# A language-model tower on one core: full-height last products, one normalisation pass less, an order for each engine, and hinted loops

**Trace summary.** How to read it: one execution, slowest core, us unless ns; L and a number is a source line. 1 busy time by engine, 2 the same in 40 slices (tenths; PEclk the granted TensorE clock), 3 DMA queues, 4 the chain that set the end, 5 groups by cost and what they waited for, 6 DMA issues and landing times.

```text
span 4579.6 us, 98679 instructions
## 1 busy us (share of the span) xinstructions
PE 4315.4 (94%) x38260; PEld 3475.1 (76%) x38260; DVE 2122.3 (46%) x5107; ACT 1991.9 (43%) x2522; POOL 967.4 (21%) x887
## 2 busy tenths in 40 slices
PE   5799999999999999999999999999999999999998
PEld 4687777777777777777777777777777777777777
DVE  4444444444444444544444444444444445444441
ACT  1344444444444444444444444444444444444442
POOL 1211222211222121222121222112221212221211
PEclk9799999999999999999999999999999999999999
DMA  3000000000000000000000000000000000000000
GB/s 86 5 8 7 3 8 8 8 8 4 5 8 8 8 8 2 7 8 8 8 8 1 8 8 8 8 5 5 8 8 8 8 2 7 8 8 8 8 1 8
DMA packets 40357, 40.90 MB, mean 9 GB/s; under 512 B 12064, under 2 KB 36512, under 8 KB 39968
## 3 DMA queue, kind: packets, MB, share of 16 engines
q1 hardware_dynamic: 33824, 22.03, 1.7%
q0 software_dynamic: 6144, 12.59, 1.0%
HBM read 22.02 MB, written 12.58 MB: 8 GB/s over the span
## 4 chain that ended last, share of the span: by engine, by line
PE 80%; DVE 8%; issue 8%; ACT 2%; POOL 1%; SPq 0%; DMA 0%; DVEq 0%; ACTq 0%; POOLq 0%
PE db L1067 26%; PE u L871 6%; PE att L989 5%; PE u L875 5%; PE u L872 5%; PE u L879 5%; PE att L964 4%; PE ob L1001 4%; PE u L889 4%; DVE top L711 3%; PE ob L1007 2%; PE ob L975 2%; PE att L911 2%; PE att L917 1%; ACT prob L532 1%
## 5 line engine op out<-in xcount | busy, mean ns | idle before, releaser
L1067 PE MATMUL db<-w,hid 128*128 128x192 f32 x7680 | 1387.8, 331 | 36.7 <-DVE xf L769 29.5
L1067 PEld LDWEIGHTS db<-w,hid 128*128 128x128 f32 x7680 | 1239.5, 190 | 119.7 <-DVE xf L769 48.7
L557 ACT ACTIVATE hid<-u,b 128x512 f32<-128x512 f32 x960 | 660.5, 688 | 1413.4 <-PE u L889 775.8
L711 DVE TENSOR_REDUCE top<-att 128x12 f32<-128x1536 f32 x256 | 450.0, 1758 | 231.9 <-PE att L964 231.9
L776 DVE SCALAR_TENSOR_TENSOR xf<-db,comb,xf 128x192 f32<-128x192 f32 x512 | 213.9, 418 | 706.1 <-PE db L1067 701.7
L871 PE MATMUL u<-fa,w_hi 128*128 128x512 f32 x960 | 478.5, 498 | 63.7 <-issue 63.0
L532 ACT ACTIVATE prob<-att 128x1536 f32<-128x1536 f32 x256 | 371.9, 1453 | 246.8 <-PE att L989 245.7
L494 POOL TENSOR_TENSOR xf<-xf,eb 128x192 f32<-128x192 f32 x128 | 75.6, 591 | 1636.5 <-DVE xf L776 1636.5
L875 PE MATMUL u<-fa,w_hi 128*128 128x512 f32 x960 | 397.9, 415 | 0.1
L879 PE MATMUL u<-fa,w_tail 128*128 128x512 f32 x960 | 396.9, 413 | 0.0
L872 PE MATMUL u<-fa,w_lo 128*128 128x512 f32 x960 | 396.6, 413 | 0.0
(11 more groups left out here) (186 smaller groups left out, 6814.2 us busy)
## 6 DMA issues: line engine op xcount, KB each, us to landing
out<-xf SPq DMA_DIRECT2D x128, 96.0 KB, 1.6
w<-in_exp_w SPq DMA_DIRECT2D x4, 576.0 KB, 10.0
emb<-in_table,idx POOLq DMA_INDIRECT x128, 2.7
hid<-in_exp_w SPq DMA_DIRECT2D x4, 384.0 KB, 4.4
hid<-in_exp_w SPq DMA_DIRECT2D x8, 192.0 KB, 4.6
w<-in_mlp_w SPq DMA_DIRECT2D x1, 576.0 KB, 8.1
idx<-in_ids SPq DMA_DIRECT2D x32, 2.0 KB, 1.6
hid<-in_qk_w SPq DMA_DIRECT2D x2, 192.0 KB, 5.2
```

What stands on the lines that cost most here:

```text
L557: act.activation(hid[:, b % 2, i, :], U[u % 2][:, :], ACT.Gelu, bias=b1[:, b, i:i + 1]).then_inc(gelu_done, 1)
L711: dve.tensor_reduce(top[:, i % 2, :, :].rearrange("p c (j r) -> p j c r", j=J)[:, :, :, D], A[:, :, 0:CW].rearrange("p j (c n) -> p j c n" ...
L1067: mm = pe.matmul(dst, hid[:, b % 2, m, tok], w2[b][:, m, :], start=(m == 0), stop=(m == MH - 1))
```

**Old kernel.**

- time, median of 3 runs: 4581.19 us (4579.38 to 4582.93)
- profiled execution: time: 4581.38 us
- profiled execution: span: 4579.6 us
- TensorE busy: 4315.4 us (94%), 38260 products
- VectorE, ScalarE, GpSimd busy: 2122.3, 1991.9, 967.4 us
- mean granted TensorE clock: 0.973 of full speed
- 250 to 4430 us: TensorE busy: 4010.64 of 4180 us, granted clock 0.98

**Task.**

```python
h = where(x == 0, 0, take(W.T, x))
h = h + attn(_layernorm(h), L0_attn_*)           # 12 heads, width 16
z = _layernorm(h)                                # h is kept for the last sum
y = _ln(z, ln1_g, ln1_b); z = z + attn(y, in_w, in_b, out_w, out_b)
z = z + gelu(z @ mlp_w1 + mlp_b1) @ mlp_w2 + mlp_b2
xm = _ln(z, ln2_g, ln2_b)
comb = softmax(top2(xm @ gate_w.T + gate_b))     # over NEXP = 4
out = h + z + sum_e comb_e * (gelu(xm @ exp_w1[e] + exp_b1[e]) @ exp_w2[e] + exp_b2[e])
```

**Patch.** The fifth product of `up` and `qk` takes all 128 rows, with the tail's remainder always in the upper partitions, and follows the other four of its own block. The second attention computes its scale factors from the first statistics: one power of var + eps for the residual that is kept, and one of var (1 + eps) + eps squared for both normalisations at once; VectorE normalises into `nx` from `r1` directly and writes the kept residual later, in a step of its own. Each engine gets its own interleaving string. The loop is made by `nc.Fori` for one engine with `hint_back_edge=True`.

```diff
-        steps += [("stats", L, 0)] + ([("renorm", L, 0)] if L else []) + [("norm", L, 0), ("turn", L, 0)]
+        steps += [("stats", L, 0), ("norm", L, 0), ("turn", L, 0)] + ([("keep", L, 0)] if L else [])
...
-ORDER = "AFFFFFAFFFAFAFFAFAAAAFAFFFFFAFFAFAFFAAFAFFAAFAAFFAFAFFAFFAFFAAFAFFAFAFFAFAAAAAFAFFAFAFAFFAAFFFAFAAAAFAFAFAFFAFAFAFAFF"
+PE_ORDER = "FAFFFFFFAFAFAFAFAAAFFAFFFFAFFFAFAFFAFFAAFFAFFAAFAFAFAFFAFAFAFAAFFAFAAAFAAAFAAFAFAFFFAFAFFAAFFAFAAFAAFAFAFAFAFFFAAFFFA"
+ACT_ORDER = "FAFAFFFFFFFFAFAFAAFAFFAAFFFAFAFAFFFFAAAAFAAFFAFFFAFFAAFAFFAFFFAAAAAFAAFAAFAFAFFFFFAAAFAFAFAAAFFAFAAFAAAFFAAFFAFAFFFFF"
+DVE_ORDER = "FAFFFAFFFFAFAFFFAFAAFFAAFFAFAFAAAFFFFFAAAFFFAFAFFFFAAFFAAFAFFAAAFAAAFFAAFAAAFFAFAAFFFFAFFAAFAAFAFAFAFFAAFAFFAFAFAFAFF"
+POOL_ORDER = "AFFFFFAAAAFFFAFAAAFAFFFAAAFAFFAAFAFAAFAFAAFAFAFFAFAAFFAFAFAFAFFAFFFFFAFFAFAFFAAFFFFAAAAAFAFFFAAFFFFFAAFFAAAFAFAFAFFF"
...
-            with eng.Fori(2, groups) as g:
+            with nc.Fori(2, groups, engines=[eng.engine], hint_back_edge=True) as g:
                 both(g, g - 1)
...
-                        rstd(g, stats_ready, a_mv, a_ve, ve_ready, a_rs, rstd_ready, 2, nx_ready, 1)
-                elif step == "renorm":
-                    rstd(g, stats_ready, a_mv, a_ve, ve_ready, a_rs, rstd_ready, 3, x1_ready, 1)
+                        pool.tensor_scalar(a_ve[:, 0, :], a_mv[:, :, 1], EPS, None, ALU.add)
+                        pool.tensor_scalar(a_ve[:, 1, :], a_mv[:, :, 1], 1.0 + EPS, EPS * EPS, ALU.mult,
+                                           ALU.add).then_inc(ve_ready, 1)
+                        pool.wait_ge(ve_ready, count(ve_ready, g, 2))
+                        pool.tensor_tensor(out=a_rs[:, :, :], in0=a_ve[:, :, :], in1=mhalf[:, :, :],
+                                           op=ALU.pow).then_inc(rstd_ready, 1)
...
-                elif step == "renorm":
-                    normalise(g, r0, r1, a_mv, a_rs, rstd_ready, 2, x1_ready)
-                    dve.wait_ge(x1_ready, count(x1_ready, g, 1))
-                    statistics(g, r0, a_bn, bn_ready, a_mv, stats_ready, 3)
+                elif step == "keep":
+                    normalise(g, r0, r1, a_mv, a_rs[:, 0, :], rstd_ready, 2, x1_ready)
...
-                    normalise(g, nx, r0 if L else emb, a_mv, a_rs, rstd_ready, 1 if L == 0 else 3, nx_ready)
+                    normalise(g, nx, r1 if L else emb, a_mv, a_rs[:, L, :], rstd_ready, L + 1, nx_ready)
...
+            def weights_first(dst, w, c, x, parts=None):
+                cols = slice(c * P, (c + 1) * P)
...
+                pe.matmul(dst, w.hi[:, cols], x[0][:, :], start=True, stop=False)
+                pe.matmul(dst, w.lo[:, cols], x[0][:, :], start=False, stop=False)
...
+                pe.matmul(dst, w.hi[:, cols], x[1][:, :], start=False, stop=False)
...
+                pe.matmul(dst, w.tail[:, cols], x[2][:, :], start=False, stop=False)
...
+                return pe.matmul(dst, w.tail[:, cols], x[3][:, :], start=False, stop=True)
...
-                        low_tail(U[0][:, :], w1[b], i, fa, False, True).then_inc(up_done, 1)
-                        low_tail(U[1][:, :], w1[b], i + 1, fa, True, False)
-                    else:
-                        four_products(U[1][:, :], w1[b], i, fa, False, True).then_inc(up_done, 1)
+                    weights_first(U[u % 2][:, :], w1[b], i, fa, parts).then_inc(up_done, 1)
```

More of the change, by code:

```diff
@@ L63 @@
 FFN = ffn_steps()
[L66 to L72, removed]
-ORDER = "AFFFFFAFFFAFAFFAFAAAAFAFFFFFAFFAFAFFAAFAFFAAFAAFFAFAFFAFFAFFAAFAFFAFAFFAFAAAAAFAFFAFAFAFFAAFFFAFAAAAFAFAFAFFAFAFAFAFF"
+PE_ORDER = "FAFFFFFFAFAFAFAFAAAFFAFFFFAFFFAFAFFAFFAAFFAFFAAFAFAFAFFAFAFAFAAFFAFAAAFAAAFAAFAFAFFFAFAFFAAFFAFAAFAAFAFAFAFAFFFAAFFFA"
+ACT_ORDER = "FAFAFFFFFFFFAFAFAAFAFFAAFFFAFAFAFFFFAAAAFAAFFAFFFAFFAAFAFFAFFFAAAAAFAAFAAFAFAFFFFFAAAFAFAFAAAFFAFAAFAAAFFAAFFAFAFFFFF"
+DVE_ORDER = "FAFFFAFFFFAFAFFFAFAAFFAAFFAFAFAAAFFFFFAAAFFFAFAFFFFAAFFAAFAFFAAAFAAAFFAAFAAAFFAFAAFFFFAFFAAFAAFAFAFAFFAAFAFFAFAFAFAFF"
+POOL_ORDER = "AFFFFFAAAAFFFAFAAAFAFFFAAAFAFFAAFAFAAFAFAAFAFAFFAFAAFFAFAFAFAFFAFFFFFAFFAFAFFAAFFFFAAAAAFAFFFAAFFFFFAAFFAAAFAFFAFAFFF"
+assert all(o.count("A") == len(ATT) and o.count("F") == len(FFN) for o in (PE_ORDER, ACT_ORDER, DVE_ORDER, POOL_ORDER))
 def tower(nc, x_ids, W, qk_w, v_w, qk_b, v_b, out_w, out_b, ln1_g, ln1_b, mlp_w1, mlp_b1, mlp_w2, mlp_b2,
@@ L147, in tower @@
         before = sb("before", [P, NEXP, NEXP])
-        mhalf = sb("mhalf", [P, T])
+        mhalf = sb("mhalf", [P, 2, T])
         idx = sb("idx", [P, T], I32)
@@ L167, in tower @@
         a_mv = sb("a_mv", [P, T, 2])
-        a_ve = sb("a_ve", [P, T])
-        a_rs = sb("a_rs", [P, T])
+        a_ve = sb("a_ve", [P, 2, T])
+        a_rs = sb("a_rs", [P, 2, T])
         xf = sb("xf", [P, T, E])
@@ L211, in tower @@
         h0_ready = sem("h0_ready", 1)
[L212 to L215, removed]
+        bn_ready = sem("bn_ready", 2)
+        stats_ready = sem("stats_ready", 2)
+        ve_ready = sem("ve_ready", 2)
+        rstd_ready = sem("rstd_ready", 2)
         x1_ready = sem("x1_ready", 1)
@@ L365, in count_in, with drive @@
             return sum(32 if pieces[j][0] == "tail" else 16 for j in range(i % STAGES, i + 1, STAGES))
-        def drive(eng, attention, feed_forward):
-            order = merged_order()
+        def drive(eng, attention, feed_forward, order):
             for step in ATT:
@@ L399, in _ @@
                 const(pool.memset(t[:, :], 0.0), False)
-            const(pool.memset(mhalf[:, :], -0.5), False)
+            const(pool.memset(mhalf[:, :, :], -0.5), False)
             const(pool.memset(ident[:, :], 0.0), False)
@@ L418, in _ @@
                                      base=D - 1, pattern=[[SR, J]], channel_multiplier=-1))
-            pool.memset(a_ve[:, :], 0.0).then_inc(const_ready, 1)
+            pool.memset(a_ve[:, :, :], 0.0).then_inc(const_ready, 1)
             def rstd(g, stats, mv, ve, ve_sem, rs, rs_sem, n, last_sem, last_n):
@@ L430, in rstd @@
                     pool.wait_ge(last_sem, count(last_sem, g, last_n))
-                pool.tensor_tensor(out=rs[:, :], in0=ve[:, :], in1=mhalf[:, :], op=ALU.pow).then_inc(rs_sem, 1)
+                pool.tensor_tensor(out=rs[:, :], in0=ve[:, :], in1=mhalf[:, 0, :], op=ALU.pow).then_inc(rs_sem, 1)
             def attention(g, step, L, i):
@@ L443, in attention @@
                 elif step == "stats":
+                    pool.wait_ge(stats_ready, count(stats_ready, g, L + 1))
                     if L == 0:
-                        rstd(g, stats_ready, a_mv, a_ve, ve_ready, a_rs, rstd_ready, 1, nx_ready, 0)
-                    else:
-                        rstd(g, stats_ready, a_mv, a_ve, ve_ready, a_rs, rstd_ready, 2, nx_ready, 1)
-                elif step == "renorm":
-                    rstd(g, stats_ready, a_mv, a_ve, ve_ready, a_rs, rstd_ready, 3, x1_ready, 1)
+                        if any_yet(x1_ready, g, 0):
+                            pool.wait_ge(x1_ready, count(x1_ready, g, 0))
+                        apart(pool, g)
+                        pool.tensor_scalar(a_ve[:, 0, :], a_mv[:, :, 1], EPS, None, ALU.add).then_inc(ve_ready, 1)
+                        pool.wait_ge(ve_ready, count(ve_ready, g, 1))
+                        pool.tensor_tensor(out=a_rs[:, 0, :], in0=a_ve[:, 0, :], in1=mhalf[:, 0, :],
+                                           op=ALU.pow).then_inc(rstd_ready, 1)
+                    else:
+                        pool.wait_ge(nx_ready, count(nx_ready, g, 1))
+                        apart(pool, g)
+                        pool.tensor_scalar(a_ve[:, 0, :], a_mv[:, :, 1], EPS, None, ALU.add)
[3 more added lines that the diff above has]
+                        pool.tensor_tensor(out=a_rs[:, :, :], in0=a_ve[:, :, :], in1=mhalf[:, :, :],
+                                           op=ALU.pow).then_inc(rstd_ready, 1)
                 elif step == "v" and i == 0:
-                    pool.wait_ge(nx_ready, count(nx_ready, g, L + 1))
-                    if L == 0:
+                    if L == 1:
+                        pool.wait_ge(x1_ready, count(x1_ready, g, 1))
+                    else:
+                        pool.wait_ge(nx_ready, count(nx_ready, g, 1))
                         if any_yet(handoff, g, 0):
@@ L494, in feed_forward @@
                     pool.tensor_tensor(out=xf[:, i, :], in0=xf[:, i, :], in1=eb[:, i, :], op=ALU.add).then_inc(final, 1)
-            drive(pool, attention, feed_forward)
+            drive(pool, attention, feed_forward, POOL_ORDER)
         @block.scalar
@@ L569, in _ @@
             act.wait_ge(ready, 1)
-            drive(act, attention, feed_forward)
+            drive(act, attention, feed_forward, ACT_ORDER)
         @block.vector
@@ L603, in _ @@
                     dve.wait_ge(split_hi, i + 1)
[L604 to L613, removed]
+                    dve.tensor_tensor(out=w.tail[EB:P, :], in0=s[EB:P, 0:w.cols], in1=w.tail[EB:P, :].bitcast(F32),
```

(41 more changed lines are left out.)

**Predicted.** The prediction took TensorE, busy for 94% of the span, as the bound. It summed 58 + 35 + 35 + 5 = 133 us of savings, so 4581 - 133 = 4448 us, range 4395 to 4520.

**Effect.** Change in run time: +1.0%.

The changed kernel took 4626.5 us (median of 4 runs, 4621.84 to 4628.96) against 4582.06 us for the kernel before beside it: a ratio of 1.010, with a 95% interval of 1.0085 to 1.0115. It is 44 us slower, where 133 us less had been forecast, and it lies outside the predicted range.

What follows compares the result with a forecast made beforehand.

Steps and rivals of the forecast that it cites:

- The premise that TensorE bounds the kernel: Whole kernel: TensorE is busy for 94% of the span, so only changes to its own stream or its gaps count.
- the new interleavings: Engines' instruction orders: could add or close waits; taken as zero with a wide margin, since in-order queues can stall one another.
- steady passes cover the chain of the second normalisation with feed-forward work: Second attention: feed-forward work hides the chain in steady passes, so shortening it helps only the uncovered first group, some 5 us.
- The full-height products: Last products of up and qk: replacing half-height ones saves 58 us over 480 first-layer pairs and 35 us in qk.
- the 1.09 us of the whole sequence: From tail product through half-height pair to the follower's end: 1.09 us, against 0.92 us with two full-height products.
- The loop hint: Loop head: removes most of TensorE's 63.0 us idle in 29 places; 35 us counted, as ScalarE's copy must still be awaited.
- The shorter chain of the second normalisation: Second attention: saves some 5 us, only in the first group, which feed-forward work does not cover.
- The named way to the other side: Half-height overheads reappear as full-price products (110 us), hint and orders give nothing: near 4690 us; chance of slower 0.09.
- the two large terms of the sum: Full-height last products, 58 us in the first layer plus 35 us in qk, and the loop hint, 35 us.

**Why the prediction was wrong.**

The main cause of the measured outcome is GpSimd's own interleaving string. It holds back the expert-bias sums until the second attention's statistics are there and then runs them beside VectorE's normalisation, whose four instructions a group rose from 377 to 1705 ns each. TensorE waited 222.0 us for them, against 21.3 us before. With the three sums moved back ahead of the statistics and nothing else altered, the changed kernel took 4412.89 us instead of 4626.5 us: of the 214 us in the span, 170 us are this wait and 45 us are TensorE's products, which ran at a granted clock of 0.982 instead of 0.966. With the sums moved behind the statistics in the kernel before and nothing else altered, that kernel took 4829.65 us instead of 4585.13 us, the time of the kernel before beside it. With the sums of the changed kernel half as wide, the instruction took 1004 ns and the kernel 4522.11 us, so what counts is the length of the GpSimd instruction that each one waits for.

The Trainium skill's page "SBUF — State Buffer" states, under "Who interferes with whom", that VectorE and GpSimd share a port pair as an exclusive lock, and that a `tensor_scalar` of VectorE in a two-port mode fully blocks while GpSimd holds it. The traces agree with that rule: the four instructions lasted 6.76 us with sum instructions of 1.47 and 1.80 us, 3.86 us with ones of 0.83 and 0.99 us, 1.25 us with none. No run took the two-port mode itself away, so the collision is shown and the port as its mechanism is not.

Point by point:

- The premise that TensorE bounds the kernel and that a term counts only through TensorE's own stream or a gap in it held. What came out otherwise is that a new gap opened, from an engine that is 21% busy.
- The step that failed is the new interleavings, put at zero "with a wide margin". They were worth about 214 us to the worse by one string alone (4626.5 - 4412.9 us). The prediction did name in-order queues that stall one another, but did not look at which GpSimd instructions would meet which VectorE instructions. The strings in the diff show that they meet, and a sum instruction took 1.48 to 1.85 us before; what a meeting costs was not in the rows that were read.
- With it failed the statement that steady passes cover the chain of the second normalisation with feed-forward work. Under the new strings TensorE waited for it in 33 places instead of 2, and with the sums moved back still about 1.1 us in each steady pass.
- The full-height products, 93 us: alone they gave 75 us. TensorE's busy time fell by 109 us, more than reckoned, and 42 us came back as waits for VectorE. One step was misread on the way: the product behind the half-height pair takes 0.33 us (2049.54 to 2049.87 us), not 0.34 us; the 1.09 us of the whole sequence are right.
- The loop hint, 35 us: alone it gave 63 us. The term was too small, because only 11.9 us of waiting for ScalarE's copy stayed behind it, and because TensorE's busy time fell by another 21 us at a granted clock of 0.980 instead of 0.973, which the term did not hold.
- The shorter chain of the second normalisation, 5 us in the uncovered first group: TensorE's gap there went from 9.34 to 5.92 us, that is 3.4 us less.
- The named way to the other side, products at full price on top, near 4690 us, did not come about: the products alone made the kernel faster. The kernel became slower by another way, which the forecast had priced at nothing.

With this collision taken out the kernel saves 172 us (4585.13 to 4412.89 us) against the 133 us of the sum. That the two large terms of the sum come near is partly luck: products and hint alone add up to 138 us against the 128 us reckoned, because one was 18 us too large and the other 28 us too small. How the other 34 us divide between the remaining strings, the normalisation and their interplay was not tried.

**What to carry to other kernels.**

When the order on one engine is changed, ask what its instructions will run beside, and not only what they wait for: GpSimd instructions of 1.5 to 1.8 us, whose result nobody needed for another 40 us, stretched four VectorE instructions of 0.4 us so far that TensorE had to wait for them. A mean that rises fourfold at the same shape, from 377 to 1705 ns, is the sign; look for a neighbour of the same length in the timeline. And an engine whose string puts a wait for a late result ahead of other work shifts that work to the moment at which the result comes, here after 32.62 us of idling.

**What the runs showed of the hardware.**

- Not every VectorE instruction waited. At 2084.66 us the subtraction into `xa`, which reads PSUM and one tile of SBUF, took its usual 0.69 us while a GpSimd sum ran from 2084.34 to 2086.18 us.
- The sums did not slow down beside VectorE: 1474 and 1811 ns in the kernel after, 1475 and 1827 ns before.
- A stall of TensorE costs more than its length. Behind the 6.59 us idle its 512-column products started about 0.43 us apart for some 3 us, at a granted clock of 0.50; behind the 1.11 us idle with the sums moved back they started 0.31 us and from then on 0.23 to 0.24 us apart, at a granted clock of 1.00.
- Two half-height products on different halves of the array were no bargain: with the steps into and out of them the sequence took 1.09 us where full-height ones take 0.92 us. The Trainium skill's page "TensorEngine Tiling (Array Packing)" states under "Key Properties" that changing the tiling mode drains TensorE. That agrees with the steps at its edges, 0.33 us into the pair and 0.33 us behind it where full-height products step by 0.23 us; but a step of 0.31 us also stands behind full-height transposes (2122.16 to 2122.47 us with the sums moved back), so no run here shows how much of it is the drain.
- The loop's turn without the hint cost TensorE 63.0 us in 29 places, at most 2.5 us each; with it no gap without a releaser was left, only waits for ScalarE's copy, 11.9 us in 31 places.
